# Spreading K and Q in one hop inside SBUF and running the scores on 64-row halves of the array

## The chip, the cores and the metric

The kernel runs on one core of one Trainium2 chip. The metric is the device time of one execution in microseconds; most executions of one kernel agree within 0.3%.

## The reference, cut to what matters

Two layers, each an attention and a feed-forward part, over B = 4 batch elements of S = 256 tokens with D = 128 features, 16 heads of 8 dimensions, and a context of 512 tokens:

```
x = x + xattn0(layernorm(x), ctx)            # scores / sqrt(128), no mask
x = x + ffn0(layernorm(x))                   # the layers shown here use only its norms, gamma and beta
x = x + xattn1(layernorm(x), ctx, mask)      # scores / sqrt(8), mask over (256 x 512)
x = x + ffn1(layernorm(x))                   # up 128->512, 3-tap conv, silu, down 512->128, both quantised
# in each attention: q = x Wq, k = ctx Wk, v = ctx Wv, p = softmax(q k^T) per head, out = p v Wo
```

## The kernel before, in words

**Work.** A block is one (layer, batch element); there are 8, in the order of `BLOCKS` (three of layer 0, then mixed). A block has four units of four heads (`HG`); a unit has four steps, one per 128 keys (`KT`); a step has two halves, one per pair of heads. That makes 256 halves, and everything is placed on this clock of halves by the table that `schedule()` writes (`TASKS`): each engine runs the same loop over halves and, in each, the tasks of that half.

**Scores twice.** `scores` computes one tile of queries x keys (`sm`, 128x512), of which VectorE takes the row maximum (L741, in layer 1 with the mask, L744). It runs 24 halves ahead (`LEAD`). `scores_t` computes keys x queries for two heads (`st`, 2x256 columns), with the row maximum already subtracted through two extra rows, and ScalarE takes the exponential (`probs`, L616). In layer 1 an identity matmul first writes the mask into `st` (512 columns). `weighted` multiplies by V (`pv`) and runs once a step in float32. There are two `st` buffers (`NST`) and three `sm` buffers (`NSM`).

**Stacked rows.** To keep float32 accuracy with bf16 operands, K and Q are each split into three bf16 parts (`k_parts`, `q_parts`), and six products of parts are summed by stacking them as rows: 6 parts x 8 dimensions = 48 rows, plus the rows for the maximum. `kst` holds heads 0-7 in rows 0-63 and heads 8-15 in rows 64-127. `qst` has one column block per head over all 128 rows, with zeros in the half that belongs to the other heads, so that each matmul contracts 128 rows. Getting a part from "16 heads x 8 dimensions on 128 partitions" to rows goes through HBM: a write to `k_scratch` / `q_scratch` (`write_k`, `write_q`, L458, L464) and a read into the slot (`read_k`, `read_q`, L475, L489), each with a wait on SP's queue. Block 0 does the same in smaller pieces (`move_k`, `move_q`, L385 to L404, L449). There are three slots. The two rows of the maximum come from `max_rows` by a DMA of 4 KB (L495).

**TensorE.** Every score, value and projection matmul is issued as four matmuls of 32 output columns each (`grouped`, L917; `weighted` does it by its own loop, L973), on tiles of 128 rows x 32 columns; only the float32 transposes (L1008, L1027, L1059) use the whole 128 x 128. A float32 matmul of a 32-column tile shows as two records in the profile (`pv`: 512 in the order, 1024 in the trace).

Of the kernel before, what the change touches and what calls it, by code (L numbers as in the profile page):

```python
# [31 lines left out]
CLEARS = 5  # L32
# [3 lines left out]
K_READ = [96 if k < EXPANDED else 32 for k in range(NB)]  # L36
Q_READ = [48 if k < EXPANDED else 16 if k < SLOTS else 32 for k in range(NB)]
# [12 lines left out]
}  # L50

# [27 lines left out]
def schedule():  # L79
# [7 lines left out]
    for piece in range(4):  # L87
        add(-24, "clear", 1, piece)
    add(-20.5, "clear", 0, 4)
    add(-13, "clear", 1, 4)  # L90
    for piece, step in enumerate((-7.5, -6.5, -5, -4, -3)):
        add(step, "clear", 2, piece)
    add(-2, "clear", SLOTS, 0)
    for k, (layer, b) in enumerate(BLOCKS):
# [13 lines left out]
        add(s + (4.5 if k > 1 else 3), "write_k" if k >= EXPANDED else "move_k", k, 0)  # L108
        if layer == 0:
# [3 lines left out]
            add(q + (2 if k > 1 else 0.5), "write_q" if k >= EXPANDED else "move_q", k, 0)  # L113
# [4 lines left out]
        if k >= EXPANDED:  # L118
            add(max(s + 6.5, free) if k > 1 else -4.5, "read_k", k, 0)
            if layer == 0:  # L120
                add(max(s + 9, free) if k > 1 else -4, "read_q", k, 0)
# [9 lines left out]
        if layer == 0:  # L131
            k1 = AT_BLOCK[(1, b)]
            old = k1 - SLOTS if k1 >= SLOTS else None
            free = PER_BLOCK * (old + 1) if old is not None else -99
# [9 lines left out]
            add(proj_q + (1 if k in (0, 4) else 2.5), "write_q", k1, 0)  # L144
            add(max(proj_q + (3 if k in (0, 4) else 4), free), "read_q", k1, 0)
# [13 lines left out]
    add(12.5, "widen_bv", 0, 0)  # L159
    add(14, "fold_bv", 0, 0)  # L160
# [20 lines left out]
def build(nc, x, ctxT, projT, rows, cols, mask, maskT, w1T, conv, w2T, out):  # L181
# [7 lines left out]
    k_scratch = nc.dram_tensor("k_scratch", [NB, 6, 128, SK], bf16).ap()  # L189
    q_scratch = nc.dram_tensor("q_scratch", [NB, 6, 128, S], bf16).ap()  # L190

    es = ExitStack()
    with es:
# [22 lines left out]
        zeros16 = sb("zeros16", [H, S], bf16)  # L216
# [8 lines left out]
        qst = [sb(f"qst{i}", [128, H, S], bf16) for i in range(SLOTS)]  # L225
# [3 lines left out]
        mask_exp = sb("mask_exp", [128, KT, 1, S], bf16)  # L229
# [8 lines left out]
        max_parts = [sb(f"max_parts{i}", [128, QT, 2, HG], bf16) for i in range(2)]  # L238
# [56 lines left out]
        k_written, q_written = sem("k_written"), sem("q_written")  # L295
        k_read = [sem(f"k_read{k}") for k in range(NB)]
        q_read = [[sem(f"q_read{k}{i}") for i in range(2)] for k in range(NB)]
# [100 lines left out]
        def _(sp):  # L398
# [13 lines left out]
            for half in range(FIRST, LAST + 1):  # L412
                for task in TASKS.get(half, []):
                    kind, k, t = task
                    if kind == "load_second":
                        sp.wait_ge(k_read[0], K_READ[0])
                        for upper in range(2):
                            sp.wait_ge(q_read[0][upper], Q_READ[0])
# [696 lines left out]
```

## Time and profile before

| | |
|---|---|
| median of 3 runs | 319.33 us (319.27 to 321.29) |
| the profiled execution | 318.33 us, its span 316.5 us |
| TensorE (PE) busy | 267.3 us, 84% of the span |
| VectorE (DVE) busy | 254.3 us, 80% |
| ScalarE (ACT) busy | 216.6 us, 68% |
| GpSimd (POOL) busy | 102.0 us, 32% |
| granted TensorE clock, mean | 0.966 |

The busy shares are means over a start without scores, the long middle, and a last feed-forward chain; each stretch is read by itself. PE's weight loads (PEld) run beside its matmuls. Matmul records overlap: four tiles that run together are counted once.

### The profile page before, as it was taken

What the parts mean: (1) busy time and instruction counts of PE and PEld (TensorE: products, weight loads), DVE (VectorE), ACT (ScalarE), POOL (GpSimd) and SP (SyncE); (2) the same over time, 40 slices, a digit from 0 to 9 for tenths busy, and PEclk for the clock granted to TensorE, in tenths of its full rate; (3) what the DMA queues carried; (4) which work ended last, traced back from release to release, by engine and by line L of the source; (5) the groups of instructions that cost most, each with busy time, mean ns of one, the idle gap of its engine ahead of it and who ended that gap; (6) DMA issues with size and microseconds to landing.
All of it is one profiled execution on the core that took longest, in us unless ns stands there. A gap on an engine that the chain in (4) does not pass through costs nothing.

```text
span 316.5 us, 14669 instructions
## 1 busy us (share of the span) xinstructions
PE 267.3 (84%) x6218; PEld 178.8 (56%) x6218; DVE 254.3 (80%) x685; ACT 216.6 (68%) x457; POOL 102.0 (32%) x218
## 2 busy tenths in 40 slices
PE   3348889999899999998999899989999998875522
PEld 1113456666567667666665566767777555543311
DVE  5238988979979997889899989997798996464672
ACT  3013487868878887776788778787576968793543
POOL 5859735106533753262333003623010001000100
PEclk9999999999999999999999999999999999999655
DMA  4754984700631381335023500342100000000000
GB/s 132 197 119 152 177 279 133 156 21 3 175 92 49 102 152 56 107 102 103 5 83 127 102 5 6 118 88 73 53 5 4 6 2 3 21 3 2 0 19 17
DMA packets 20804, 24.09 MB, mean 76 GB/s; under 512 B 2404, under 2 KB 18052, under 8 KB 19972
## 3 DMA queue, kind: packets, MB, share of 16 engines
q1 hardware_dynamic: 19568, 22.45, 27.8%
q8 instruction: 49, 0.80, 1.1%
q10 hardware_dynamic: 1172, 0.72, 0.9%
q14 instruction: 15, 0.12, 0.2%
HBM read 13.38 MB, written 9.57 MB: 73 GB/s over the span
## 4 chain that ended last, share of the span: by engine, by line
PE 61%; DVE 11%; ACT 8%; DMA 7%; issue 6%; POOL 6%; SPq 1%; ACTq 0%; DVEq 0%; POOLq 0%
PE st L917 20%; PE pv L973 15%; PE sm L917 12%; PE side L917 9%; ACT probs L616 3%; DMA qst<-max_rows 2%; DVE masked L744 2%; PE side L1059 2%; DMA q_scratch<-q_parts 2%; ACT o_raw L623 2%; DMA k_scratch<-k_parts 1%; DMA qst<-q_scratch 1%; DVE row_max L741 1%; DVE y L879 1%; DMA ctx_sb<-ctxT 1%
## 5 line engine op out<-in xcount | busy, mean ns | idle before, releaser
L616 ACT ACTIVATE probs<-st 128x512 f32<-128x512 f32 x256 | 149.1, 596 | 49.9 <-PE st L917 47.6
L917 PE MATMUL sm<-kst,qst 128*32 128x512 bf16 x1024 | 109.6, 385 | 13.5 <-DMA qst<-q_scratch 9.5
L917 PE MATMUL st<-qst,kst 128*32 128x256 bf16 x2048 | 109.3, 273 | 1.0 <-issue 0.9
L741 DVE TENSOR_REDUCE row_max<-sm 128x1 f32<-128x512 f32 x128 | 82.0, 682 | 19.8 <-PE sm L917 19.1
L744 DVE CUSTOM_DVE_ANT_0 masked<-sm,mask_max 128x512 bf16<-128x512 f32 x128 | 84.5, 686 | 10.6 <-PE sm L917 9.1
L917 PEld LDWEIGHTS st<-qst,kst 128*32 128x32 bf16 x2048 | 66.5, 97 | 34.6 <-issue 2.4
L973 PE MATMUL pv<-probs,vst 128*32 128x256 f32 x1024 | 82.5, 383 | 3.1 <-ACT o_raw L623 2.3
L917 PE MATMUL st<-mask_exp,id 128*32 128x512 bf16 x512 | 54.3, 380 | 3.3 <-ACT probs L616 2.1
L917 PEld LDWEIGHTS sm<-kst,qst 128*32 128x32 bf16 x1024 | 35.2, 97 | 22.3 <-issue 14.1
L973 PEld LDWEIGHTS pv<-probs,vst 128*32 128x32 f32 x1024 | 32.3, 109 | 16.3 <-ACT o_raw L623 8.3
L578 POOL CAST max_parts<-row_max 128x8 bf16<-128x8 f32 x32 | 7.0, 219 | 89.8 <-DVE row_max L744 66.9
L583 POOL TENSOR_SCALAR var_eps<-moments 128x2 f32<-128x2 f32 x20 | 4.4, 222 | 66.0 <-DVE moments L765 65.8
L917 PEld LDWEIGHTS st<-mask_exp,id 128*32 128x32 bf16 x512 | 17.9, 96 | 11.4 <-ACT probs L616 4.1
L917 PE MATMUL side<-ctx_sb,proj 128*32 128x256 f32 x128 | 11.7, 443 | 4.7 <-DMA ctx_sb<-ctxT 4.7
L688 ACT ACTIVATE max_rows<-side 8x256 bf16<-8x256 bf16 x32 | 11.5, 359 | 5.4 <-PE side L1016 5.4
L584 POOL TENSOR_TENSOR rstd<-var_eps,neghalf 128x2 f32<-128x2 f32 x20 | 14.4, 721 | 1.7
L552 POOL TENSOR_TENSOR k_rest<-k_f,k_parts 128x256 f32<-128x256 f32 x15 | 10.4, 694 | 7.8 <-ACT k_f L645 4.8
L623 ACT ACTIVATE o_raw<-pv 128x256 f32<-128x256 f32 x32 | 12.1, 379 | 0.8 <-PE pv L973 0.8
L671 ACT ACTIVATE vst<-side 128x256 f32<-128x256 f32 x16 | 6.2, 391 | 9.2 <-POOL vst L532 7.0
L917 PE MATMUL side<-proj,ctx_sb 128*32 128x128 f32 x256 | 10.7, 291 | 0.0
L744 DVE DVE_READ_ACCUMULATOR2_ANT row_max<- 128x1 f32 x128 | 10.6, 83 | 0.0
L558 POOL TENSOR_TENSOR k_parts<-k_rest,k_parts 128x256 bf16<-128x256 f32 x15 | 10.1, 674 | 1.2
(121 smaller groups left out, 324.0 us busy)
## 6 DMA issues: line engine op xcount, KB each, us to landing
kst<-k_scratch SPq DMA_DIRECT2D x14, 384.0 KB, 5.7
k_scratch<-k_parts SPq DMA_DIRECT2D x7, 384.0 KB, 2.7
qst<-q_scratch SPq DMA_DIRECT2D x14, 192.0 KB, 5.3
k_scratch<-k_parts SPq DMA_DIRECT2D x7, 256.0 KB, 3.1
q_scratch<-q_parts SPq DMA_DIRECT2D x7, 192.0 KB, 2.8
k_scratch<-k_parts SPq DMA_DIRECT2D x10, 128.0 KB, 2.5
q_scratch<-q_parts SPq DMA_DIRECT2D x7, 128.0 KB, 2.5
ctx_sb<-ctxT SPq DMA_DIRECT2D x2, 256.0 KB, 3.0
```

Of the source, the lines that this page charges most:

```text
L552: link(nc.gpsimd.tensor_tensor(rest, src, parts[0], ALU.subtract))
L558: nc.gpsimd.tensor_tensor(parts[2], rest, parts[1], ALU.subtract).then_inc(k_split, 1)
L578: link(nc.gpsimd.tensor_copy(max_parts[k % 2][:, :, 0, :], row_max[k % 2][:, :, :]))
L584: nc.gpsimd.tensor_tensor(rstd[NTH[task] % NM][:, :], var_eps[NTH[task] % NM][:, :], neghalf[:, :], ALU.pow).then_inc(rstd_done, 1)
L616: nc.scalar.activation(probs[step % NP][:, 2 * odd:2 * odd + 2, :], st[half % NST][:, :, :], ACT.Exp, scale=SCALES[layer]).then_inc(exp_do ...
L623: nc.scalar.activation(o_raw[:, u % NJ, :], pv[:, :], ACT.Copy).then_inc(pv_emptied, 1)
L688: nc.scalar.activation(max_rows[k % 2][:, :], side16[0:2 * HG, 0:S], ACT.Copy).then_inc(emptied[bank], 1)
L741: nc.vector.tensor_reduce(m_out, sm[count % NSM][:, :], X, ALU.max).then_inc(max_taken, 1)
L744: nc.vector.tensor_tensor_reduce(masked[:, n % 2, :], sm[count % NSM][:, :], mask_max[:, n // HG, :], 1.0, MASK_EXP, ALU.add, ALU.max, m_o ...
L917: ins = nc.tensor.matmul(out[c:c + 32], lhsT[:, c:c + 32], rhs, start=start, stop=stop)
L973: ins = nc.tensor.matmul(pv[32 * g:32 * g + 32, :], vst[k % SLOTS][:, kt, HG * j + g, :], probs[step % NP][:, g, :], start=kt == 0, stop=k ...
L1059: ins = nc.tensor.transpose(side[:, 128 * c:128 * c + 128], y[:, c, 128 * t:128 * t + 128], id32[:, :])
```

## The change

Two parts that need each other.

**One hop.** `spread` moves one part from `k_parts` or `q_parts` to the slot directly: rows `m, m+8, m+16, ...` of the slot take copy `m`. A row is now 8 x dimension + copy, in each half of 64 rows; the heads' order in the projection weights (`by_dim`) is changed so that this is one strided DMA inside SBUF. Six DMAs replace the writes and reads of a block's K, six those of its Q. The slot's old contents must be free before the DMA (`slot_free`). The HBM scratch tensors, the zero rows and their DMAs are gone. `qst` has half the columns (no zeros for other heads), so its clearing is half as large.

**64-row halves.** Heads 0, 1 of each unit sit in rows 0-63, heads 2, 3 in rows 64-127. `scores` and `scores_t` contract 62 and 64 rows. In one half of the loop `scores_t` is on one 64-row half of the array and `scores` on the other (`max_tile` picks the order), and the two heads of `scores_t` are issued around `scores`. The mask matmul contracts 64 rows too, which needs a copy of the mask with its row halves swapped (`swap_mask`). `weighted` runs for two steps at once, in every fourth half. The two rows of the maximum now take two DMAs.

```diff
+        def spread(eng, stack, parts, part, copies, landed):
+            for m in copies:
+                eng.dma_start(stack[m:128:DH, :, :], parts[:, part, :]).then_inc(landed, 16)
+        def slot_free(eng, k):
+            if k >= SLOTS:
+                eng.wait_ge(st_filled, 2 * PER_BLOCK * (k - SLOTS + 1))
+            else:
+                eng.wait_ge(slot_set[k], SLOT_SET[k])
...
                     elif kind == "move_k":
+                        slot_free(sp, k)
+                        for h in range(2):
+                            wait_emptied(sp, ("proj_k", k, h))
+                        spread(sp, kst[k % SLOTS], k_parts, 0, (0, 3, 5), k_moved[k])
...
-                    elif kind == "write_k":
-                        sp.wait_ge(k_split, NTH[("split_k", k, 1)] + 1)
-                        for lo, n in ((0, 3), (3, 2), (5, 1)):
-                            sp.dma_start(k_scratch[k, lo:lo + n].rearrange("p r c -> r p c"), k_parts[:, 0:n, :]).then_inc(k_written, 16)
...
+                ins = grouped(st[n % NST][:, g, :], kst[k % SLOTS][rows, 2 * j + g, 128 * kt:128 * kt + 128],
+                              qst[k % SLOTS][rows, 2 * j + g, :], start=layer == 0, stop=layer == 0 or g == 1)
...
+                t, g = max_tile(m)
+                rows = slice(64 * (g // 2), 64 * (g // 2) + PARTS)
+                grouped(sm[count % NSM][:, :], qst[k % SLOTS][rows, 2 * j + g % 2, 128 * t:128 * t + 128],
+                        kst[k % SLOTS][rows, 2 * j + g % 2, :], start=True, stop=True).then_inc(sm_filled, 1)
...
             for half in range(FIRST, LAST + 1):
-                if 0 <= half + 1 < 2 * STEPS:
-                    scores_t(half + 1)
-                count = half + LEAD
+                n, count = half + 1, half + LEAD
+                if 0 <= n < 2 * STEPS:
+                    scores_t(n, 0)
                 if 0 <= count < 8 * UNITS:
                     scores(count // 8, count % 8)
+                if 0 <= n < 2 * STEPS:
+                    scores_t(n, 1)
                 for task in TASKS.get(half, []):
                     if task in JOB:
                         job(task)
-                if half % 2 == 0 and 0 <= half // 2 - 1 < STEPS:
-                    weighted(half // 2 - 1)
+                if half % 4 == 0 and 0 < half <= 2 * STEPS:
+                    for step in (half // 2 - 2, half // 2 - 1):
+                        weighted(step)
```

TensorE in the first steps of layer 0, before. `sm` are `scores`, `st` are `scores_t`, `pv` is V's product, all on 128-row tiles:

```order
L917 MATMUL st<-qst,kst 32x256 x8
L917 MATMUL sm<-kst,qst 32x512 x4
L973 MATMUL pv<-probs,vst 32x256 x4
L917 MATMUL st<-qst,kst 32x256 x8
L917 MATMUL sm<-kst,qst 32x512 x4
L1016 MATMUL side<-id,max_parts 8x128 x2
L917 MATMUL st<-qst,kst 32x256 x8
L917 MATMUL sm<-kst,qst 32x512 x4
L973 MATMUL pv<-probs,vst 32x256 x4
```

The same place after. `st` and `sm` are on 64-row tiles, `pv` and `side` on 128-row tiles:

```order
L844 MATMUL sm<-kst,qst 32x512 x4
L844 MATMUL st<-qst,kst 32x256 x4
L905 MATMUL pv<-probs,vst 32x256 x8
L844 MATMUL st<-qst,kst 32x256 x4
L844 MATMUL sm<-kst,qst 32x512 x4
L844 MATMUL st<-qst,kst 32x256 x4
L948 MATMUL side<-id,max_parts 8x128 x2
L844 MATMUL st<-qst,kst 32x256 x4
L844 MATMUL sm<-kst,qst 32x512 x4
L844 MATMUL st<-qst,kst 32x256 x8
```

Four `st` matmuls now stand on either side of each `sm`, and `pv` comes in eights. Over the whole of TensorE's order the tile height or width changes 44 times before (only at the 128x128 matmuls) and 321 times after.

SP's queue for block 0's K and Q, and the loads behind them, before:

```order
L449 DMA k_scratch<-k_parts 128x512 x2
L404 DMA kst<-k_scratch 8x4096 x2
L449 DMA k_scratch<-k_parts 128x512
L404 DMA kst<-k_scratch 16x4096 x2
L404 DMA kst<-k_scratch 24x4096 x2
L393 DMA qst<-q_scratch 24x2048
L393 DMA qst<-q_scratch 16x2048
L393 DMA qst<-q_scratch 8x2048
L419 DMA proj<-projT 128x512
```

After; three more DMAs for Q's first part stand on ScalarE's queue, as three of the writes and three of the reads did before:

```order
L370 DMA proj<-projT 128x256
L352 DMA kst<-k_parts 16x8x512 x6
L352 DMA qst<-q_parts 16x8x256 x3
L377 DMA proj<-projT 128x512
L378 DMA rows_sb<-rows 128x512
```

Ahead of the first scores SP issues nine DMAs where it issued eleven, and none of them waits for another one to land.

GpSimd between block 0's K and block 1's norm, before:

```order
L541 MEMSET kst 128x1024 x2
L544 MEMSET qst 128x1024 x2
L531 MEMSET vst 128x2048
L532 MEMSET vst 128x64
L531 MEMSET vst 128x2048
L532 MEMSET vst 128x64
L583 TENSOR_SCALAR var_eps<-moments 128x2
L584 TENSOR_TENSOR rstd<-var_eps,neghalf 128x2
```

After:

```order
L475 MEMSET kst 128x1024 x2
L472 MEMSET qst 128x1024
L463 MEMSET vst 128x2048
L464 MEMSET vst 128x64
L463 MEMSET vst 128x2048
L464 MEMSET vst 128x64
L515 TENSOR_SCALAR var_eps<-moments 128x2
L516 TENSOR_TENSOR rstd<-var_eps,neghalf 128x2
```

One of the two `qst` clearings is gone; the rest of the queue stands as it did.

## Rows read from the trace of the kernel before

**Rows 1.** The page's part 4, the chain that ended last, by engine.

```profile
PE 61%; DVE 11%; ACT 8%; DMA 7%; issue 6%; POOL 6%; SPq 1%; ACTq 0%; DVEq 0%; POOLq 0%
```

**Rows 2.** Busy us (instructions) of each engine in four stretches.

```profile
core 0: us, PE busy (x) PEld busy (x) DVE busy (x) ACT busy (x) POOL busy (x), PEclk, DMA share, GB/s
36.00:50.00 14.00, 12.74 (x278) 8.35 (x278) 12.60 (x25) 11.11 (x25) 6.97 (x16) 1.00 0.74 204
50.00:260.00 210.00, 201.82 (x4919) 140.69 (x4920) 189.39 (x528) 162.90 (x346) 65.87 (x150) 1.00 0.29 72
260.00:290.00 30.00, 24.33 (x613) 15.45 (x612) 15.93 (x48) 22.76 (x47) 1.34 (x4) 1.00 0.03 8
290.00:317.00 27.00, 9.48 (x186) 6.06 (x184) 16.09 (x46) 11.23 (x20) 0.93 (x2) 0.59 0.03 10
```

**Rows 3.** ACT's exponentials (L616), one per half, in the middle stretch.

```profile
50.00:260.00 210.00, 124.72 (x214) 1.00 0.29 72
```

**Rows 4.** PE groups by form: busy us, mean ns of one.

```profile
L917 PE MATMUL sm<-kst,qst 128*32 128x512 bf16 x1024 | 109.6, 385 | 13.5 <-DMA qst<-q_scratch 9.5 <-issue 1.6 <-DVE row_max L741 1.5
L917 PE MATMUL st<-mask_exp,id 128*32 128x512 bf16 x512 | 54.3, 380 | 3.3 <-ACT probs L616 2.1 <-DMA qst<-max_rows 1.2
```

**Rows 5.** PE in order of time at 101 us: start, length, matmuls.

```profile
100.98 0.40 PE L917 MATMUL st<-qst,kst 128*32 128x256 bf16 x8
101.20 0.40 PE L917 MATMUL sm<-kst,qst 128*32 128x512 bf16 x4
101.42 0.62 PE L917 MATMUL side<-proj,o_t 128*32 128x128 f32 x16
```

**Rows 6.** PE and PEld around one pair of 128x128 transposes.

```profile
68.48 0.40 PE L917 MATMUL sm<-kst,qst 128*32 128x512 bf16 x3 [0.36 <-issue]
...
68.81 0.20 PEld L1027 LDWEIGHTS side<-id,o_heads 128*128 128x128 f32 x2 [0.23 <-issue]
68.81 0.44 PE L1027 MATMUL side<-id,o_heads 128*128 128x128 f32 x2
...
69.18 0.64 PE L973 MATMUL pv<-probs,vst 128*32 128x256 f32 x8
...
69.63 0.40 PE L917 MATMUL st<-qst,kst 128*32 128x256 bf16 x8
```

**Rows 7.** PE at 66 us, many short matmuls of 36 columns.

```profile
65.83 0.45 PE L917 MATMUL side<-id,o_raw 128*32 128x36 f32 x29
66.11 0.28 PE L917 MATMUL st<-qst,kst 128*32 128x256 bf16 x1
66.11 0.21 PE L917 MATMUL side<-id,o_raw 128*32 128x36 f32 x3
```

**Rows 8.** The chain at the start, in order of time.

```profile
10.41 4.95 DMA q_scratch<-q_parts
...
15.79 4.34 DMA qst<-q_scratch
20.27 1.05 PE sm L917 x8
```

**Rows 9.** All engines and queues at the start, in order of time.

```profile
12.68 1.85 POOL L544 MEMSET qst<- 128x1024 f32 x2
...
19.06 0.72 POOL L584 TENSOR_TENSOR rstd<-var_eps,neghalf 128x2 f32<-128x2 f32 x1
...
21.54 0.59 DVE L779 TENSOR_SCALAR xq<-res,moments,rstd 128x128 f32<-128x128 f32 x2
...
25.45 10.85 DVE L741 TENSOR_REDUCE row_max<-sm 128x1 f32<-128x512 f32 x18 [0.41 <-PE sm L917]
...
26.72 1.60 SPq L458 DMA_DIRECT2D k_scratch<-k_parts  x3
```

**Rows 10.** DMA issues: KB each, median us from issue to landing.

```profile
k_scratch<-k_parts SPq DMA_DIRECT2D x10, 128.0 KB, 2.5
```

**Rows 11.** The chain at 170 us.

```profile
170.02 4.56 DMA k_scratch<-k_parts
...
175.48 6.07 DMA qst<-max_rows
```

**Rows 12.** Waits between 50 and 260 us: in total, times, longest.

```profile
DVE masked L744 <- PE sm L917: 8.9, 24, 0.9
DVE row_max L741 <- PE sm L917: 7.6, 21, 0.8
PEld pv L973 <- ACT o_raw L623: 5.5, 13, 0.7
```

More of the change, by code:

```diff
@@ L31 @@
 ACT_LAG = 1
-CLEARS = 5
+CLEARS = 4
+ROWS = 8 * DH
+PARTS = ROWS - 2
 SLOTS = 3
@@ L493, in _ @@
                         wait_emptied(sp, task)
-                        row = 64 * (HG * j // 8) + 6 * DH
-                        sp.dma_start(qst[k // NJ % SLOTS][row:row + 2, HG * j:HG * j + HG, :],
-                                     max_rows[k % 2][:, :]).then_inc(max_placed[k % 2], 16)
+                        sp.wait_ge(q_moved[k // NJ], MOVED[1])
+                        for upper in range(2):
+                            sp.dma_start(qst[k // NJ % SLOTS][64 * upper + PARTS:64 * upper + ROWS, 2 * j:2 * j + 2, :],
+                                         max_rows[k % 2][HG * upper:HG * upper + HG, :]).then_inc(max_placed[k % 2], 16)
                     elif kind == "store":
@@ L940, in scores_t @@
-                for g in range(2):
-                    h = HG * j + 2 * odd + g
-                    ins = grouped(st[n % NST][:, g, :], ks[:, h % 8, 128 * kt:128 * kt + 128], qs[:, h, :],
-                                  start=layer == 0, stop=layer == 0 or g == 1)
-                ins.then_inc(st_filled, 1)
-            def scores(u, n):
-                k, j, t, g = u // NJ, u % NJ, n // HG, n % HG
-                layer, b = BLOCKS[k]
-                count = 8 * u + n
-                if j == 0 and n == 0:
-                    pe.wait_ge(k_read[k], K_READ[k])
-                if HG * j % 8 == 0 and n == 0:
-                    pe.wait_ge(q_read[k][HG * j // 8], Q_READ[k])
+                u, rows = step // KT, slice(64 * odd, 64 * odd + ROWS)
@@ new lines, in scores_t @@
+                if g == 0:
+                    if kt == 0 and not odd:
+                        pe.wait_ge(max_placed[u % 2], 32 * (u // 2 + 1))
+                    if n >= NST:
+                        pe.wait_ge(exp_done, n - NST + 1)
+                    if layer == 1:
+                        if n == 2 * PER_BLOCK * AT_BLOCK[(1, 0)]:
+                            pe.wait_ge(mask_set, 2)
+                            pe.wait_ge(mask_swapped, 32)
+                        half_rows = slice(64 * odd, 64 * odd + 64)
+                        for c in range(4):
+                            col = 64 * odd + 32 * (c % 2)
+                            nc.tensor.matmul(st[n % NST][32 * c:32 * c + 32, :, :], id16[half_rows, col:col + 32],
+                                             mask_exp[half_rows, int(c // 2 != odd), kt, :, :].broadcast_to([64, 2, S]),
+                                             start=True, stop=False)
```

222 lines of the change are left out of this document (71 added, 151 removed).

## The prediction

> **What bounds the kernel now.** I read the chain of work that ended last first: 61% of it is PE, 11% DVE [rows 1]. Then the stretches. In the long middle, 50 to 260 us, PE is busy 201.8 of 210 us, DVE 189.4, ACT 162.9 [rows 2]; a reader is to see that PE leads but DVE is only 12 us behind, so what PE gives up beyond that is not gained. Whether PE is truly at its rate, and not just covered by overlapping records, shows in the order of time: eight `st` matmuls (four tiles side by side, 2 x 256 columns) start at 100.98, four `sm` matmuls (512 columns) at 101.20, the next work at 101.42 [rows 5]. Each takes 0.22 us of the array, 512 columns at the granted full clock of 2.4 GHz being 0.213 us. So in this stretch the columns are the cost. The 214 halves of it [rows 3] take 0.98 us each. DVE's idle time there is nearly all waiting for `sm`: 8.9 + 7.6 us [rows 12]. The start (to 36 us) is a chain of transfers and then DVE; the last 27 us are the feed-forward chain at a granted clock of 0.59 [rows 2], which has no scores in it.
>
> **The 64-row halves: what they save.** `sm` (512 columns, 385 ns a record, four at once) and the two `st` groups are of equal length [rows 4, 5]. After the change they are on different halves of the array. If both halves stream together, a half of layer 0 costs 0.213 us for both where it cost 2 x 0.213, and in layer 1 the 512 mask columns [rows 4] and `st` run on one side, one after the other, with `sm` beside the second: again 0.213 us less. Middle: 214 x 0.213 = 45.6 us off PE. No row shows two row halves at once, so the saving lies between 0 and 45.6; the nearest row is that of the four column tiles, which do run together [rows 5], and I take the whole of it. Twelve matmuls must then start in 0.213 us, 18 ns each with its weight load. The 32 matmuls of 36 columns between 65.83 and about 66.15 us [rows 7] came at 10 ns each, so issuing isn't a limit.
>
> The Trainium skill (TensorE: Matmul & The Clock Gate, Part 3) says that row and column tiles compose, with 10.6 times the speed measured for sixteen 32x32 tiles. By it the saving is whole, as taken here; no row of this trace shows it.
>
> **The 64-row halves: what they cost.** The order changes tile shape 321 times instead of 44, 277 more. What a change of shape costs shows at the transposes, the only ones of 128x128 [rows 6]. `sm` starts at 68.48; its last tile, which the row merges with the others, would end its stream near 68.71, from the transposes' start at 68.81 and the end of `sm` at 68.88, less the 0.17 us that a record is longer than its columns (385 against 213 ns). The transposes' first load begins only at 68.81, and not under the matmuls ahead of it as the loads elsewhere do. `pv`, whose eight matmuls stream 0.43 us, ends at 69.82, so its stream began at about 69.22. From 68.71 to 69.22 are 0.51 us, of which the two transposes stream 0.21 (272 ns a record less 0.17): 0.29 us lost in two changes, 0.14 each. Eight more such pairs in the middle have the same spacing. In contrast the matmuls with 8 or 36 output columns, on the same tile shape as their neighbours, follow without a gap [rows 7]. For a change of height alone the trace has no row; bounds are 0 (the array doesn't care) and 0.25 (the transposes' 0.14 plus the 0.1 us of a weight load that may show fully). I take 0.14. In the middle it is 277 x 214/256 = 232 changes, 32.4 us (0 to 58).
>
> The Trainium skill (TensorEngine Tiling (Array Packing), Key Properties) has a rule that speaks against this change: switching the tiling mode, not just the tile, drains TensorE. By that rule the 32 us are due; without it they are 0, which is a rival below. The trace agrees with it at the 128x128 transposes, 0.14 us each way.
>
> **The middle, summed.** PE: 201.8 - 45.6 + 32.4 = 188.6 us. DVE's work is untouched: 189.4. Two engines now stand level at 90% of the old 210. V's product by two steps costs nothing itself: its 0.86 us burst is covered by the three `sm` buffers (DVE takes 0.6 to 0.77 us for each) and nearly by ACT's two `st` buffers at 124.7 / 214 = 0.58 us each. It also takes PE's wait for `o_raw`, 5.5 us in 13 cases [rows 12], which is moved two halves away. PE ran at 96% where it was alone; two engines that wait for each other in turn I set at 95%: 189.4 / 0.95 = 199, so -11 us. Bounds: -15 (DVE alone, at 97%) and +13 (changes at 0.25: 156.2 + 58 = 214.2, / 0.96 = 223).
>
> **One hop, in the middle.** HBM traffic goes, and with it the place where SP waits for a write to land with the maximum's DMA queued behind it: 4.56 us for the write, then 6.07 us for 4 KB of `max_rows` behind the K reads, until `st` starts late at 181.59 [rows 11]. PE's gap there is part of its 8 us of idle time; it is inside the 95%. SP now issues 6 + 6 DMAs per block and two per unit at about 0.53 us (three in 1.60 us) [rows 9], 20 per layer-0 block for 32 halves: 11 us of some 30, hidden. `slot_free` waits on slots that come free eight steps or more ahead, so nothing queues behind it.
>
> **The start.** Before, Q's write takes from 10.41 and its read ends at 20.13; the first `sm` is at 20.27 [rows 8]. After, SP issues K's six and Q's three from 7.43 on at 0.53 us each, and with the wait for Q's last part ends at about 12.2; a 128 KB write took 2.5 us [rows 10], up to 4.95 in this crowd [rows 8], so the first `sm` comes near 15.3, 5 us sooner (3 to 6). Not all of it is kept. What is late next is GpSimd: clearing `qst` (two of 0.92) loses one, so `rstd` of block 1 ends at 18.8 instead of 19.8 [rows 9], and `xq`, which stands in DVE's order behind the first row maximum only, goes from 21.54 to 18.8. From there DVE is the bound of the prologue, 18 maxima in 10.85 us without a gap [rows 9]. So -3 us (bounds 0 and -5). Between 36 and 50 us DVE is busy 12.6 of 14 [rows 2]: -0.5.
>
> **The end.** From 260 to 290 the lead is used up: `st` and `pv` run without a partner, so there is nothing to save, but about 27 changes of shape are added, 3.8 us of PE. PE is busy 24.3 and ACT 22.8 of 30 [rows 2]; I take +1 (0 to +4). After 290 only 128-row work is left: 0.
>
> **Sum.** -3 - 0.5 - 11 + 1 = -13.5 on the profiled execution's own 318.33 (span 316.5 and 1.8 around it): 304.8. It lay 1.0 under the median of the runs, so against that I forecast 306, with its own range of 299 to 314 (changes at 0.10 to 0.17, start and end at their bounds).
>
> **Rivals.** (a) *A change of height is free.* DVE is then the bound: 189.4 / 0.97 = 195, -15 in the middle, -1 before it, 0 at the end: 318.3 - 3 - 15 - 1, or 300 on the median's footing. For it: no row shows a change of height. Against: that of width costs 0.14.
> (b) *The changes cost more than the halves give,* slower than before: PE stays the bound and each change has the 0.14 us drain plus a weight load that can't be loaded ahead. The point: the gain is gone when the middle takes 212.5 us, 204 of PE at 96%, so 47.8 us for 232 changes, 0.21 us each. At 0.25: +13 in the middle, +3 at the end, -3 at the start: 332. For it: both loads at the transposes began only after the stream [rows 6]. Against: the sum of both sides there is 0.29, not 0.5.
> (c) *The halves don't stream together,* so the change doesn't do what it is built for: PE 201.8 + 32.4 = 234.2, / 0.96 = 244, +34; with start and end 318.3 + 32 + 1, about 352. For it: no row of two row halves. Against: the column tiles do.
>
> **How the numbers follow.** Forecast 0.60, (a) 0.15, (b) 0.13, (c) 0.10, the rest (a slower start, a clock that drops) 0.02. Leaving out (c) and the worst of (b) keeps 0.8: 297 to 329. A measurement of this kernel tells about 1% (3 us) from no change. Faster by more: the forecast nearly whole, and (a): 0.72. Within 1%: the upper edge of the forecast and the lower of (b): 0.10. Slower: 0.18.
>
> **What would show it.** In the trace after: `st` and `sm` of a half starting within 0.03 us of each other and the next half 0.22 us on; a gap of about 0.14 us ahead of and behind each `pv` burst of sixteen matmuls; PE and DVE both busy about 95% of the middle; the first `sm` near 15.3 and the first `xq` of block 1 near 18.8; no stall like that at 175 us. Wrong would be: `sm` starting only when `st` has streamed (c), gaps of 0.25 (b), none (a), or ACT starved during the `pv` bursts, which I cost at nothing.

## The result, and the profile after

The changed kernel takes 324.47 us (median of 4 runs, 324.04 to 329.62) against 319.30 (4 runs, 317.56 to 321.29): 1.016 of the time before, 95% interval 1.011 to 1.021. It is 1.6% slower. Times in this document are medians of all executions; the ratios and intervals leave out those that ran longer at a lower granted clock, as that of 329.62 us did. I had forecast 306, faster: the time lies outside the forecast's own 299 to 314 and only inside the wide 297 to 329, which took in part of rival (b), a dearer change of height. The direction was wrong. The profiled execution took 324.44 us.

Where the 6.1 us of span went, by the start of exponential number 0, 16, 208 and 255 of the 256 in each trace:

| us | first exponential | halves 0-16 | 16-208 | 208-255 | rest | span |
|---|---|---|---|---|---|---|
| before | 35.5 | 13.5 | 186.1 | 50.2 | 31.1 | 316.5 |
| after | 34.5 | 14.1 | 184.6 | 58.2 | 31.1 | 322.6 |
| forecast of the change | -3 | -0.5 | -11 | +1 | 0 | |
| measured | -1.0 | +0.6 | -1.5 | +8.0 | 0 | +6.1 |

(The forecast's middle was 50 to 260 us, some halves longer.) The page after: engines, the granted clock in tenths over 40 slices, and the chain that ended last.

```profile
PE 260.9 (81%) x6218; PEld 118.2 (37%) x6218; DVE 253.3 (79%) x685; ACT 212.8 (66%) x457; POOL 99.1 (31%) x215
PEclk9859599999999999999999999999997995879655
PE 61%; ACT 16%; issue 9%; DVE 6%; POOL 5%; DMA 1%; SPq 0%; DVEq 0%; ACTq 0%; POOLq 0%
```

Against [rows 1], DMA has left the chain (7% to 1%), DVE is down, and ACT has doubled. The clock row has a dip at the start and another from the slice at 242 us on.

The stretches of [rows 2], after:

```profile
core 0: us, PE busy (x) PEld busy (x) DVE busy (x) ACT busy (x) POOL busy (x), PEclk, DMA share, GB/s
36.00:50.00 14.00, 12.70 (x262) 4.67 (x254) 11.54 (x22) 10.75 (x24) 5.36 (x11) 0.79 0.53 173
50.00:260.00 210.00, 188.83 (x4940) 87.56 (x4932) 188.24 (x530) 159.49 (x348) 65.60 (x150) 0.99 0.15 40
260.00:290.00 30.00, 24.55 (x476) 10.30 (x478) 13.64 (x40) 19.41 (x40) 1.34 (x4) 0.77 0.02 7
290.00:323.00 33.00, 13.69 (x306) 8.27 (x298) 17.34 (x50) 13.81 (x25) 0.93 (x2) 0.67 0.03 9
```

and the exponentials of [rows 3] (ACT busy us, their count):

```profile
50.00:260.00 210.00, 124.15 (x214) 0.99 0.15 40
```

PE's busy time came out as summed (188.83; the sum said 188.6), and in the same 210 us the same 214 exponentials ran. PE gave up 13 us of busy time and nobody used them. The agreement is luck: with the 0.11 us for a change of height that is read below, the same sum gives 181.7, and a record is longer than its columns, so an engine that stops often looks busier than it is. In 260 to 290 PE is as busy as before, at a clock of 0.77 where it was 1.00, with 476 matmuls where there were 613.

The groups of [rows 4], after (busy us, mean ns | idle before, released by):

```profile
L844 PE MATMUL st<-qst,kst 64*32 64x256 bf16 x2048 | 98.2, 281 | 9.7 <-ACT probs L548 9.4
L844 PE MATMUL sm<-kst,qst 62*32 62x512 bf16 x1024 | 99.7, 404 | 7.7 <-DMA qst<-q_parts 4.4
L871 PE MATMUL st<-mask_exp,id 64*32 64x512 bf16 x512 | 48.4, 401 | 11.4 <-ACT probs L548 10.1
```

Single records are up to 5% longer than before; the idle time ahead of `st` is now ACT's. The waits of [rows 12], after, 50 to 260 us (total, times, longest):

```profile
ACT probs L548 <- PE st L844: 48.4, 68, 1.5
PEld st L844 <- ACT probs L548: 23.2, 53, 0.8
PEld st L871 <- ACT probs L548: 21.1, 42, 1.4
DVE masked L671 <- PE sm L844: 9.1, 18, 0.8
PE st L844 <- ACT probs L548: 7.9, 26, 0.5
DVE row_max L668 <- PE sm L844: 7.0, 12, 0.9
```

and those of the kernel before that [rows 12] left out:

```profile
ACT probs L616 <- PE st L917: 41.5, 89, 1.6
PEld st L917 <- ACT probs L616: 3.8, 12, 0.7
```

ACT waits for PE (48.4 us for 41.5, in fewer and longer waits) and PE's weight loads now wait for ACT (23.2 + 21.1 for 3.8). These loads run in part under matmuls, so their waits don't add up to PE's idle time, which is 21.2 us of the 210 where it was 8.2; they say where the 13 us went.

One place shows all of it, the order of time of PE at 60 us (to be held against [rows 5]):

```profile
60.06 1.05 PE L905 MATMUL pv<-probs,vst 128*32 128x256 f32 x16
61.04 0.29 PE L844 MATMUL st<-qst,kst 64*32 64x256 bf16 x4
61.05 0.40 PE L844 MATMUL sm<-kst,qst 62*32 62x512 bf16 x4
61.16 0.28 PE L844 MATMUL st<-qst,kst 64*32 64x256 bf16 x4
61.38 0.28 PE L948 MATMUL side<-id,max_parts 128*8 128x128 bf16 x2
```

`sm` starts 0.01 us after `st`, on the other rows; the next work starts 0.34 us after `st`, where [rows 5] needed 0.44. The halves do stream together. What is lost is at their edges: from the start of `sm` its 0.213 us of columns end near 61.27, and the 128-row work starts at 61.38, a change of height of 0.11 us. The same reading at the 205 places of the middle (halves 16 to 208) where the tile goes between 64 and 128 rows gives 0.09 to 0.10 in nearly all of them, in both directions. The chain of waits names what comes after the burst:

```profile
62.32 0.58 ACT probs L548
62.90 0.04 issue
62.94 0.29 PE st L844 x4
63.23 0.10 PE sm L844
63.33 0.01 PE st L844 x3
63.34 1.01 PE pv L905 x16
64.35 0.22 PE st L844 x4
```

An exponential frees the `st` buffer, `st` is written, a burst of sixteen `pv` records stands behind it for 1.01 us, and only then the next `st` can come. ACT, at 0.60 us an exponential, has one buffer to live on meanwhile. The forecast called this burst free, and named "ACT starved during the `pv` bursts" as a sign of being wrong.

The start, after, in order of time [rows 8, 9]:

```profile
14.76 0.63 PE L844 MATMUL sm<-kst,qst 62*32 62x512 bf16 x8 [4.39 <-DMA qst<-q_parts]
...
17.81 0.72 POOL L516 TENSOR_TENSOR rstd<-var_eps,neghalf 128x2 f32<-128x2 f32 x1
18.57 1.15 DVE L706 TENSOR_SCALAR xq<-res,moments,rstd 128x128 f32<-128x128 f32 x2 [2.46 <-POOL rstd L516]
...
23.85 9.06 DVE L668 TENSOR_REDUCE row_max<-sm 128x1 f32<-128x512 f32 x15 [0.36 <-PE sm L844]
...
29.66 1.80 POOL L463 MEMSET vst<- 128x2048 f32 x1
...
32.47 0.19 POOL L510 CAST max_parts<-row_max 128x8 bf16<-128x8 f32 x1
...
33.09 0.37 PE L948 MATMUL side<-id,max_parts 128*8 128x128 bf16 x2 [1.53 <-POOL max_parts L511]
...
33.79 0.67 PE L844 MATMUL st<-qst,kst 64*32 64x256 bf16 x16
```

The transfers did what was forecast (first `sm` at 14.76, said 15.3; `xq` at 18.57, said 18.8), but GpSimd was the next in line once more: it clears `vst` from 29.66 on and splits the second unit's maxima only at 32.47. PE's `side` waits for that with the first `st` behind it.

### The profile page after: what moved, and what is told of

Same layout as the page of the kernel before. It is cut to its first block, busy times and chain, and to the rows that moved or that the text cites. A ratio compares the mean times of both kernels' runs of the same rounds, so it can differ in the third digit from the quotient of the medians.

```text
span 322.6 us, 14721 instructions
## 1 busy us (share of the span) xinstructions
PE 260.9 (81%) x6218; PEld 118.2 (37%) x6218; DVE 253.3 (79%) x685; ACT 212.8 (66%) x457; POOL 99.1 (31%) x215
## 4 chain that ended last, share of the span: by engine, by line
PE 61%; ACT 16%; issue 9%; DVE 6%; POOL 5%; DMA 1%; SPq 0%; DVEq 0%; ACTq 0%; POOLq 0%
PE pv L905 19%; PE st L844 12%; PE side L844 11%; PE st L871 10%; ACT probs L548 8%; PE sm L844 4%; ACT o_raw L555 3%; POOL vst L463 2%; PE side L991 2%; POOL kst L475 1%; ACT y L633 1%; DMA ctx_sb<-ctxT 1%; PE side L948 1%; PE side L940 1%; PE side L959 1%
## 5 line engine op out<-in xcount | busy, mean ns | idle before, releaser
L844 PE MATMUL st<-qst,kst 64*32 64x256 bf16 x2048 | 98.2, 281 | 9.7 <-ACT probs L548 9.4
L844 PE MATMUL sm<-kst,qst 62*32 62x512 bf16 x1024 | 99.7, 404 | 7.7 <-DMA qst<-q_parts 4.4
L671 DVE CUSTOM_DVE_ANT_0 masked<-sm,mask_max 128x512 bf16<-128x512 f32 x128 | 84.3, 685 | 10.6 <-PE sm L844 9.1
L905 PE MATMUL pv<-probs,vst 128*32 128x256 f32 x1024 | 72.1, 401 | 0.6 <-ACT probs L548 0.6
L844 PEld LDWEIGHTS st<-qst,kst 64*32 64x32 bf16 x2048 | 42.5, 93 | 55.6 <-ACT probs L548 28.7
L871 PE MATMUL st<-mask_exp,id 64*32 64x512 bf16 x512 | 48.4, 401 | 11.4 <-ACT probs L548 10.1
L905 PEld LDWEIGHTS pv<-probs,vst 128*32 128x32 f32 x1024 | 29.5, 113 | 22.7 <-issue 8.5
L844 PEld LDWEIGHTS sm<-kst,qst 62*32 62x32 bf16 x1024 | 25.4, 90 | 15.7 <-DVE row_max L668 8.7
L871 PEld LDWEIGHTS st<-mask_exp,id 64*32 64x32 bf16 x512 | 12.2, 89 | 42.0 <-ACT probs L548 27.4
L844 PE MATMUL side<-id,o_raw 128*32 128x36 f32 x512 | 7.3, 199 | 4.9 <-ACT o_raw L555 4.9
L801 DVE TENSOR_TENSOR hid<-side,back_rows 128x512 f32<-128x512 f32 x8 | 5.4, 688 | 7.2 <-PE side L844 7.2
```

The lines of the kernel that those rows point to most:

```text
L671: nc.vector.tensor_tensor_reduce(masked[:, n % 2, :], sm[count % NSM][:, :], mask_max[:, t, :], 1.0, MASK_EXP, ALU.add, ALU.max, m_out).th ...
L844: ins = nc.tensor.matmul(out[c:c + 32], lhsT[:, c:c + 32], rhs, start=start, stop=stop)
L871: nc.tensor.matmul(st[n % NST][32 * c:32 * c + 32, :, :], id16[half_rows, col:col + 32], mask_exp[half_rows, int(c // 2 != odd), kt, :, :] ...
L905: ins = nc.tensor.matmul(pv[32 * g:32 * g + 32, :], vst[k % SLOTS][:, kt, HG * j + g, :], probs[step % NP][:, g, :], start=kt == 0, stop=k ...
```

## The experiments

All are built on the changed kernel unless said otherwise; ratios are to the kernel before, with 95% intervals.

**V's products every step again.**

```diff
-                if half % 4 == 0 and 0 < half <= 2 * STEPS:
-                    for step in (half // 2 - 2, half // 2 - 1):
-                        weighted(step)
+                if half % 2 == 0 and 0 <= half // 2 - 1 < STEPS:
+                    weighted(half // 2 - 1)
```

> The changed kernel with V's products after every step again, not by two steps. Theory A (ScalarE starves: a pv burst of 16 records and its two changes of tile shape take 1.3 us while ScalarE has two st buffers, 1.2 us of work, and PE then waits for ScalarE in the other halves): the burst is halved, the middle gets 5 to 10 us shorter, about 316 us. Theory B (the changes of shape themselves, 0.11 us each, are what fills PE): up to 128 more changes cost up to 14 us, about 335 us. Both at once would leave it near 324.

314.22 us, 0.985 (0.973 to 0.997), near theory A's 316. Halves 16 to 208 took 180.8 us where the changed kernel took 184.6, although the order now changes shape 394 times for 321. Undoing the burst turns the loss into a gain; the burst costs more than the changes that it saves.

**The burst alone, in the kernel before.** The same edit the other way round, on 128-row tiles, so without any change of shape.

> The kernel before with V's products by two steps: the burst without any change of tile shape, 0.86 us of PE under two exponentials of 0.6. If it is the burst alone that starves ScalarE, it costs here too: 324 us or more. If it takes the burst together with the changes of shape around it and PE's following wait, 318 to 321 us.

322.37 us, 1.012 (1.008 to 1.015): +2.6 us in 16 to 208 and +1.6 after, between the two outcomes expected. The burst has a cost of its own without any change of shape, but some 3 to 4 us, where the changed kernel loses 10 by it; the rest comes only in the changed kernel, where PE, DVE and ACT are close to each other.

**A third buffer for the exponentials.** `NST` 3 and, since PSUM is full, `NSM` 2.

> The changed kernel with three st and two sm buffers instead of two and three; the burst of V's products by two steps stays. Theory A (ScalarE starves during the burst): ScalarE now has three exponentials, 1.8 us, under the 1.3 us burst, and its waits for st fall by a third or more; VectorE, with one tile less, may lose part of it again: 317 to 324 us. If starving of ScalarE is not the cause, the lost sm buffer costs alone: 328 or more.

326.0 us, 1.015 (1.008 to 1.022). The wait that I wanted gone stayed (45.4 us; 42.9 in the changed kernel), and another came, 50 to 240 us:

```profile
ACT probs L548 <- PE st L844: 45.4, 62, 2.1
PEld sm L844 <- DVE row_max L668: 15.9, 27, 1.4
PEld sm L844 <- DVE row_max L671: 15.7, 29, 2.3
```

The `sm` buffer that was taken away was as necessary: the first exponential comes at 38.4 for 34.5, and halves 16 to 208 take 188.0. There the run can't separate the theories, as two things were changed. But in the last 23 halves no `sm` is left, so only the third `st` buffer counts. These halves in the changed kernel, with the fillers described below, and here:

```profile
260.73:291.49 30.76, 25.31 (x494) 10.38 (x486) 12.91 (x38) 19.44 (x39) 1.34 (x4) 0.78 0.02 7
261.83:287.80 25.97, 21.27 (x650) 10.50 (x646) 12.90 (x38) 19.33 (x39) 1.33 (x4) 1.00 0.04 9
270.19:293.12 22.93, 18.73 (x490) 9.06 (x482) 12.91 (x38) 18.93 (x40) 1.33 (x4) 1.00 0.03 9
```

22.9 us with the burst and all its changes of height still there, as in the kernel before (23.0). With two buffers it was 26.0 at the same clock of 1.00, part of which can be the fillers' own matmuls, and 24.6 with fillers but no burst. So at the end the burst costs through ACT's two buffers. The granted clock is 1.00 here although nothing works on the idle 64 rows.

**The scores on one row half.** In `max_tile`, `2 * (m % 2)` becomes `2 * (1 - m % 2)`, so `scores` and `scores_t` of a half of the loop share their rows.

> The changed kernel with scores on the same 64-row half as scores_t in each half of the loop, so that the two can't stream together: nothing else changes. If PE's columns are still near the bound, 232 x 0.213 = 49 us come back less the idle time that PE now has, 350 to 365 us. If the middle is set by the round trip between PE and ScalarE or by VectorE (theory A), PE has room and it costs 10 to 25 us, 335 to 350.

350.46 us, 1.097 (1.081 to 1.112), at the border of the two outcomes expected. In order of time `sm` starts when the first `st` group has streamed, and the second group after it:

```profile
90.23 0.39 PE L844 MATMUL sm<-kst,qst 62*32 62x512 bf16 x4
90.45 0.28 PE L844 MATMUL st<-qst,kst 64*32 64x256 bf16 x4
90.66 1.07 PE L905 MATMUL pv<-probs,vst 128*32 128x256 f32 x16
91.66 0.29 PE L844 MATMUL st<-qst,kst 64*32 64x256 bf16 x4
91.78 0.39 PE L844 MATMUL sm<-kst,qst 62*32 62x512 bf16 x4
```

So the streaming together is worth 22 us (the two traces) to 26 (the medians) in the changed kernel, and rival (c) is out. It also bears on an estimate of PE's own work over halves 16 to 208. Before, PE is busy 179.2 of 186.1 us. Less 192 x 0.213 for shared halves and plus 277 x 0.75 x 0.11 for changes of height it is 161 us after; without the sharing 202. Here the 192 halves took 206.3, of which the estimate fills 98%, and in the changed kernel 184.6, of which it fills 87%. The records are busy 194.7 and 167.0 us there (94% and 90%), so the estimate is good to a few per cent.

**One hop alone.** The kernel before with `spread` for K and Q (Q in two DMAs per copy, to keep its zeros), contraction over 128 rows and `pv` every step.

> The one-hop part of the change alone: K and Q go inside SBUF to rows ordered by dimension then copy, but qst keeps a column block per head with zeros in the other half, all score and mask matmuls contract 128 rows in the old order, V's products come after every step, and the clearings stand as before. Q takes two DMAs per copy. My account: the first scores tile near 16 us, of which GpSimd's chain lets 2 to 3 us through to the first exponential, no stall at 175 us (about 2 us), the middle as before: 314 to 317 us. Rival (the DMAs inside SBUF or their issue on SP hold the middle up): 320 or more.

319.41 us, 1.003 (0.999 to 1.007), where I had expected 314 to 317. The first maximum came at 17.42 (before 20.93, after 15.42), but the first exponential at 36.1 (before 35.5). SP and PE there:

```profile
31.61 1.88 SPq L359 DMA_DIRECT2D qst<-q_parts  x3
...
33.59 1.44 SPq L434 DMA_DIRECT2D qst<-max_rows  x2
...
35.45 0.61 PE L853 MATMUL st<-qst,kst 128*32 128x256 bf16 x8 [2.97 <-DMA qst<-max_rows]
```

The DMA of the maxima, ready since 32.64 (ACT's copy), stood behind block 1's Q DMAs on SP. In this form one hop brings nothing by itself: the front of the chain got shorter and SP's queue took it back. Part of that is the form: a block's Q takes twelve DMAs here and six in the changed kernel, each 0.60 us of SP's queue in the chain that sets the first `st`. A version with one hop, 128 rows and only six Q DMAs was not run, so what one hop is worth at the start stays open; in halves 16 to 208 it is 185.8 us for 186.1.

**One more change of height, and its control.** A matmul of 8 columns between two `st` groups, in every fourth half, on 128 rows; the control is the same matmul on 64 rows (`id16[64:128, ...]`).

```diff
+                    if n % 4 == 3:
+                        nc.tensor.matmul(st[n % NST][0:32, 0, 0:8], id16[:, 0:32], id16[:, 0:8], start=True, stop=True)
```

> The changed kernel with one matmul of 8 columns on a 128-row tile ahead of the scores_t of every fourth half, between the bursts: 64 places, nearly all with two more changes of tile shape, at 0.11 us each by the trace. If PE's own time is the bound, +14 us, 338. If the round trip PE to ScalarE is, part of it fits under the exponential that runs: +3 to +9.

> The control of the last one: the same matmul of 8 columns in the same places, but on a 64-row tile of the half that scores_t uses there, so that the shape doesn't change. All theories: within 1.5 us of the changed kernel, 323 to 326.

328.02 us, 1.011 (1.003 to 1.019), and the control 323.25, 1.005 (1.000 to 1.011). In halves 16 to 208, 188.0 against 185.0: 3.0 us for 48 places, 96 changes, which at 0.11 us are 10.6 of PE's time. But the first of these traces is of that kernel's longest execution (331.51 us; three others took 323.6 to 326.5), and the whole times spread by 8 and 11 us. No price can be taken from this pair. The control also missed what was expected of it: 1.005, where the changed kernel is at 1.016. In its last 23 halves the granted clock was 0.94 for 0.78, and its executions at a mean clock of 0.95 took 319.1 and 319.2 us, those at 0.914 took 323.1 to 323.9. So up to 4 us of a difference between two such kernels can be the clock that an execution happened to get.

**Keeping the array's other half at work where only one is used.** Unread matmuls of 62 rows and 512 columns on the idle row half, at the start (before the first `st`) and, from four halves after the last `scores`, one ahead of each of the two `st` groups; the part for the end:

```diff
+            def end_filler(n, which):
...
+                rows = slice(64 * (1 - odd), 64 * (1 - odd) + PARTS)
+                grouped(sm[1 - odd][:, :], qst[k % SLOTS][rows, 2 * j, 0:128],
+                        kst[k % SLOTS][rows, 2 * j, :], start=True, stop=True)
```

> The changed kernel with matmuls added whose results nobody reads, on the 64-row half of the array that is idle: one beside each scores tile ahead of the first scores_t (start), and two per half where scores has run out (end). Clock theory (the granted clock fell to 0.58 to 0.77 from 10 to 45 us and from 260 to 290 us because only half of the rows worked): the clock is back at or near 1.00 in both, the end gets 4 to 7 us shorter and the start about 1, 317 to 320 us. Rival (the clock follows the idle time of PE, not the rows, or the end is slow by the changes of shape): the clock and the 324 us stay.

320.41 us, 1.006 (1.002 to 1.010), with 4% more matmul records than the changed kernel. 260 to 290 us:

```profile
260.00:290.00 30.00, 24.49 (x736) 11.91 (x736) 14.70 (x43) 22.09 (x46) 1.33 (x4) 1.00 0.03 8
```

The granted clock is 1.00 where it was 0.77, at the same busy time of PE, and halves 208 to 255 take 53.1 us for 58.2. So at a clock of 1.00 the end is 5.1 us shorter, of 8.0 lost. That the idle rows alone lower the clock doesn't follow: with the third `st` buffer it was 1.00 over the last 23 halves, and in the control above 0.94, both without fillers. At the start the clock stayed low against what was expected (0.71 in 10 to 34 us; after 0.74).

**GpSimd's clearing of the third V slot later.** `(-7.5, -6.5, -5, -4)` becomes `(-7.5, -6.5, -5, -3)`.

> The changed kernel with the clearing of the third vst slot one step later, where it stood before the change, behind the split of unit 1's maxima. Theory (GpSimd's queue: the 2.0 us clearing moved ahead of that split delays the first scores_t): the first exponential comes about 1.1 us sooner (33.4 us) and the whole is 323.4 us. Rival (PE at half clock is late there by itself): no change, 324.4.

323.21 us, 1.015 (1.005 to 1.026). First exponential at 33.7 for 34.5; the clock from 10 to 34 us was also higher here (0.92 for 0.74). But the clock doesn't move this point: in the trace with halved maxima and the clearing where it was, the clock was 0.97, GpSimd split the maxima at 32.62 and the first exponential came at 34.6. With the clearing later it splits them at 30.71. So the 0.8 us are the clearing's.

**All three together** (`pv` every step, fillers, later clearing), the version that the runs so far pointed to.

> V's products after every step, the vst clearing one step later, and the unread matmuls on the idle row half at start and end, all three on the changed kernel. If the three gains add (10, 1 and 4 us by the runs of each alone): 310 us, 3% under the kernel before. If the gain of the first was partly the clock, as that of the third: 313.

310.47 us, 0.976 (0.972 to 0.980): 2.4% faster than before. First exponential 33.1, halves 16 to 208 in 181.7, 208 to 255 in 51.1.

**Where the middle's gain is: relieving one neighbour.** Row maxima over columns 256 to 512 only (the scale of the exponential then times 0.02), or exponentials over half the columns from the fifth step on; each on the kernel with `pv` every step and on the kernel before.

```diff
-                        nc.vector.tensor_reduce(m_out, sm[count % NSM][:, :], X, ALU.max).then_inc(max_taken, 1)
+                        nc.vector.tensor_reduce(m_out, sm[count % NSM][:, 256:512], X, ALU.max).then_inc(max_taken, 1)
```

> The changed kernel with V's products after every step, and VectorE's row maxima over 256 of the 512 columns only (half the keys are left out of the maximum, and the exponential's scale is lowered so that it stays finite; ScalarE's work is as long as before). That takes about 0.27 us off VectorE per half, 5 us in the start. If VectorE is what bounds the middle now, as the prediction's sum has it, the middle gets 15 us or more shorter: below 296 us. If it is the order of PE with its changes of shape and the round trip to ScalarE, the middle stays within 5 us: 305 to 310.

> The kernel before with the same shorter maxima (half the keys left out, the exponential's scale lowered). PE's columns bound its middle: only the start gains, 312 to 317 us. If VectorE bounded a good part of it, below 308.

```diff
+                    cut = S if step < NP else S // 2
+                    nc.scalar.activation(probs[step % NP][:, 2 * odd:2 * odd + 2, 0:cut], st[half % NST][:, :, 0:cut], ACT.Exp,
```

> The changed kernel with V's products after every step, and ScalarE's exponential over half the columns of each tile from the fifth step on (the other half of probs keeps old values; V's products are as long as before). 0.2 us or more off ScalarE per half. Round-trip theory (PE waits for an exponential before each scores_t, ScalarE for the scores_t behind it, and two buffers can't even that out): though ScalarE is busy only 78% of the middle, the 192 halves from the 16th to the 208th get 10 us or more shorter than the 180.8 us without it, where the same relief of VectorE gave 3.6. Rival (PE's own time with its changes of shape is the bound): under 4 us.

> The kernel before with the same shorter exponentials. PE's columns bound its middle: 192 halves stay within 4 us of 186.1.

**Relieving both,** with `pv` every step and with the burst:

> V's product every step, row maxima over half the columns and exponentials over half the columns (from the fifth step on; the scale of the exponential 0.02 of its own): both neighbours of TensorE relieved. TensorE's own work over halves 16 to 208 comes to 167 us (179.2 before, less 192 x 0.213 for the shared halves, plus 262 changes of height at 0.11). Theory A, the three engines wait for each other in turn and TensorE is the floor: 168 to 172 us in that stretch, against 175.1 and 177.2 with one neighbour relieved, about 300 us in all. Rival B, TensorE's own work is larger than this sum says and is the bound already: 175 and no better than with ScalarE alone relieved, 304 us.

> The changed kernel (V's product by two steps) with both neighbours relieved in the same way. TensorE's own work is 161 us by the same sum (208 changes). Theory A, the burst costs only through ScalarE's two buffers, which an exponential of half the length drains sooner: the stretch falls by more than 9.5 us from its 184.6, to 165 to 173, level with the kernel above or under it. Rival B, the burst itself stops TensorE for as long whatever ScalarE does: 176 to 180, several us above the kernel above.

| halves 16 to 208, us | as it is | DVE halved | ACT halved | both |
|---|---|---|---|---|
| before | 186.1 | 184.8 | 186.8 | |
| 64-row halves, `pv` every step | 180.8 | 177.2 | 175.1 | 170.9 |
| the changed kernel (burst) | 184.6 | | | 171.6 |
| whole time, us: before | 319.3 | 317.41 | 313.65 | |
| `pv` every step | 314.22 | 308.64 | 304.51 | 297.54 |
| the changed kernel | 324.47 | | | 301.7 |

ACT halved, with `pv` every step, takes 5.7 us off the 192 halves, where the expectation had 10 or more and its rival under 4: it fits neither. The trace of the kernel before with ACT halved is of its longest execution (315.56 us, median 313.65). The ratios of the six relieved kernels: before with DVE halved 0.996 (0.992 to 1.000), with ACT 0.981 (0.974 to 0.989); `pv` every step 0.969 (0.965 to 0.974), 0.957 (0.951 to 0.963), both 0.937 (0.932 to 0.942); the burst with both 0.950 (0.946 to 0.955).

Before, neither neighbour's relief moves the middle by more than 1.3 us: PE bounds it alone. With 64-row halves each does, and both together as much as their sum (9.9 against 3.6 + 5.7), down to 170.9; PE's own work there, by the estimate above with 350 extra changes, is 167. With both relieved the burst costs 0.7 us net where it cost 3.8: 3.1 of it went through the neighbours' buffers. It is net because the burst also takes 73 changes away, 6 us of PE's time over these halves by the same sum, and those 6 us show in neither pair; what holds the changed kernel at 171.6, 10 above PE's 161, is open. The windows 50 to 240 us of the changed kernel and of that with `pv` every step and ACT halved, one after the other:

```profile
50.00:240.00 190.00, 171.90 (x4526) 79.60 (x4526) 170.39 (x480) 145.03 (x318) 64.42 (x146) 1.00 0.17 43
```

```profile
50.00:240.00 190.00, 179.39 (x4716) 76.87 (x4704) 178.14 (x507) 115.14 (x333) 64.33 (x145) 1.00 0.16 42
```

In the first three engines are at 90, 90 and 76% and none is the bound. In the second PE and DVE stand at 94% each: near the 95% that the forecast took, but only with ACT's work cut.

**The order inside a half.** Both on the best version: `pv` at the head of the following half, or `scores` ahead of the first `st` group.

> The three gains together (changed kernel with V's products after every step, clearing later, unread matmuls) and V's products put at the head of the next half, ahead of the wait for the exponential instead of behind scores: PE then has work that is ready while the exponential runs. Round-trip theory: 3 to 8 us off the middle, 303 to 308 us. Rival (the order doesn't matter, PE is full): 310 as without it. It could also lose, where scores_t then comes later than the exponential needs it: 312 or more.

> The three gains together and scores issued ahead of both parts of scores_t, so that the wait for the exponential no longer holds up VectorE's tile. If VectorE's waits for sm (11 us in the middle) cost time: 306 to 309 us. Since relief of VectorE gave 3.6 us only, no more than that is expected: 309 to 311.

310.04 us, 0.974 (0.967 to 0.980), and 309.53, 0.971 (0.966 to 0.976). Neither differs from 310.47 by more than the intervals. Where `pv` stands doesn't matter; how much of it stands together does.

## Why the prediction was wrong

**Right: the saving on the array.** "If both halves stream together" was chosen as whole. `st` and `sm` start 0.01 us apart, and taking it away costs 22 to 26 us. The Trainium skill (TensorE: Matmul & The Clock Gate, Part 3) has row and column tiles composing; this trace agrees.

**Right in kind, a little high: the change of height.** 0.14 us taken, 0.11 read at 60 us and 0.09 to 0.10 over the middle. The two changes at the transposes of [rows 6] cost no more: by the starts of the single records the second transpose begins at 68.98 and `pv` at 69.18, not 69.22, which leaves about 0.10 for each change and 0.06 between the transposes. Rival (a), that it is free, is out; so is (b), whose price began at 0.21. The Trainium skill's rule (TensorEngine Tiling (Array Packing), Key Properties) that a change of mode drains the engine agrees with these 0.09 to 0.11 us. How much of it shows in the time of a loop that waits anyway, no run here settles.

**Wrong: "V's product by two steps costs nothing itself".** This is the step that turned the sign: without it the kernel is 1.5% faster than before, with it 1.6% slower. It was argued from the `sm` buffers and that ACT's two `st` buffers "nearly" cover 0.86 us. With the change of height the burst holds PE from 60.06 to 61.04 and the half behind it another 0.34: 1.32 us until ACT has its next tile, where two full buffers last it 1.20 and one of them is mostly half done. Measured between the two kernels: 1.8 us in the first 16 halves, 3.8 in 16 to 208 and 3.5 in 208 to 255 (58.2 for 54.7, in both at a clock of 0.77 to 0.78 over 260 to 290), 10 us of whole time.

**Wrong: the middle's balance.** "Two engines that wait for each other in turn I set at 95%: 189.4 / 0.95". There are three. ACT, at 76%, looked idle enough to be left out, but with two buffers PE and ACT are tied half by half, as PE and DVE are with three. Even without the burst the gain over halves 16 to 208 was 5.3 us, not 9.9 (11 x 192 / 214); it is 8.9 with DVE relieved, 11.0 with ACT, 15.2 with both.

**Wrong: the clock had 0.02 of chance.** At the end the forecast's +1 became +8. With the clock at 1.00 (fillers) 5.1 of it went; the rest, 2.9, is the burst and the changes, inside the 0 to +4 stated. In 260 to 290 no `sm` runs beside `st` any more, so 64 rows work where 128 did, and PE's busy share didn't fall (24.55 us for 24.33). But the third `st` buffer gave 1.00 on 64 rows too, and took 7.6 of the 8.0 us away (50.6): the dip went with ACT's two buffers as well as with the idle rows, and the runs don't say which part each has.

**Half right: the start.** The transfers came as summed, each within 0.6 us. The gain was 1.0 of the 3 us, inside the bounds 0 and -5. The step missed a second place in GpSimd's queue, the clearing of `vst` at 29.66 ahead of the maxima's split. With it later the first exponential came at 33.7, and with fillers and `pv` every step added at 33.1, 1.8 and 2.4 sooner than before. The clock of 0.74 for 1.00 in 10 to 34 us cost nothing here: with the clearing where it was, four traces of 64-row kernels at clocks from 0.64 to 0.97 (`pv` every step as it is, with DVE halved, with ACT halved, with both) have the first exponential at 34.5 to 34.7.

**Right: one hop in the middle.** No stall like that of [rows 11] is left (DMA 7% to 1% of the chain). But alone, with twelve Q DMAs, it was worth nothing measurable (1.003).

**A slip in the sum.** The forecast's upper edge of 314 is too low for its own bounds: with changes at 0.17 PE has 195.6 us in the middle, / 0.96 = 204, 5 above the 199; with start at 0 and end at +4 that is 317. The measured time lies above this too.

Open: what sets the clock at the start. In 10 to 34 us it was 0.74 in the changed kernel, 0.64 with `pv` every step, whose work there is the same, 0.92 with the later clearing and 0.96 and 0.97 with halved maxima. In the kernel before it was 1.00, and 0.79 with ACT halved, whose work there is the same too. Open is also what sets it at the end, as said above. And the fillers were tried only in full; how few do was not.

## What to carry to other kernels

Taking work off the bounding engine pays only until its neighbours wait for it in turn: count buffers between the engines, not only busy shares, and ask how long the longest uninterrupted job is against the buffers that it must be covered by. Batching to save fixed costs (here 73 changes of shape, some 8 us of array time at 0.11 each, an estimate) makes that job longer; cut once both ways before it is believed. And an edit that leaves part of the array idle is to be checked for the granted clock in the stretch where nothing else runs.

## What the runs showed of the hardware

- Matmuls on rows 0-63 and 64-127, each of four 32-column tiles, stream together: their starts lie 0.01 us apart, and on the same rows the kernel took 22 us more in the trace.
- Going between 64-row and 128-row tiles takes 0.09 to 0.11 us of PE each way, as does going between 128x32 and 128x128 tiles; the changed kernel's middle has 205 changes of height, and nearly all of them measure so. The next weight load begins only after it (in the lines at 60 us with the matmul at 61.38).
- The granted clock fell to a mean of 0.77 in a stretch where PE's records were busy 82% of the time with the scores on 64 rows, and was 1.00 in the same stretch with the other 64 rows given unread work, PE as busy (24.49 of 30 us). The last 23 halves took 23.0 us before at 1.00, 30.8 after at 0.78, 26.0 with fillers at 1.00, and 22.9 with a third `st` buffer at 1.00 without fillers.
- `pv` bursts show the two levels plainly: 1.05 us for sixteen at 60 us, where the granted clock is 1.00 (2.4 GHz), and at the end 1.96, where it is 0.50 (1.2 GHz):

```profile
274.62 1.96 PE L905 MATMUL pv<-probs,vst 128*32 128x256 f32 x16
```
